# A two-layer decoder step on eight cores: new load order in front, other mixing and window steps behind, and other units multiplied in fp32

**Profile.** How to read it: one execution, slowest core, us unless ns; L and a number is a source line. 1 busy time by engine, 2 the same in 40 slices (tenths; PEclk the granted TensorE clock), 3 DMA queues, 4 the chain that set the end, 5 groups by cost and what they waited for, 6 DMA issues and landing times.

```text
span 276.9 us, 4292 instructions; the slowest of 8 cores (267.2 to 276.9 us)
## 1 busy us (share of the span) xinstructions
PE 235.1 (85%) x1702; PEld 156.8 (57%) x1702; DVE 141.1 (51%) x292; ACT 88.5 (32%) x126; POOL 128.0 (46%) x151
## 2 busy tenths in 40 slices
PE   7496399999999999978998899296279699987995
PEld 5495399999534443428655593192067295442451
DVE  1544534646475995540381514745885515433572
ACT  2114001203878644001316718209110113313330
POOL 8810016982397498059921727949923700000000
PEclk9889588888888888885866668668758778885788
DMA  3999999998849380399999707649800000000001
GB/s 99 330 267 222 352 338 318 335 354 278 296 135 321 150 302 6 89 347 285 210 276 337 250 0 237 218 135 331 271 26 1 0 2 2 0 2 0 0 2 38
DMA packets 9492, 49.58 MB, mean 179 GB/s; under 512 B 1560, under 2 KB 2586, under 8 KB 4091
## 3 DMA queue, kind: packets, MB, share of 16 engines
q1 hardware_dynamic: 9228, 48.47, 54.2%
q0 software_dynamic: 240, 0.79, 1.7%
HBM read 48.99 MB, written 0.26 MB: 178 GB/s over the span
## 4 chain that ended last, share of the span: by engine, by line
PE 68%; DVE 14%; DMA 9%; issue 3%; ACT 3%; SPq 2%; DVEq 0%
PE psum L479 17%; PE psum L490 12%; DMA scratch<-in_ctx_t 9%; PE psum L616 5%; PE psum L654 5%; PE psum L498 5%; PE psum L854 4%; PE psum L564 3%; PE psum L880 3%; PE psum L463 2%; PE psum L747 2%; DVE ybuf L1133 1%; DVE scratch L1464 1%; PE psum L770 1%; PE psum L791 1%
## 5 line engine op out<-in xcount | busy, mean ns | idle before, releaser
L1622 POOL TENSOR_TENSOR low<-ring 128x512 bf16<-128x512 f32 x80 | 83.7, 1078 | 81.2 <-DMA ring<-in_weights 62.5
L888 ACT ACTIVATE scratch<-psum 128x512 bf16<-128x512 f32 (+4 forms) x25 | 13.3, 545 | 58.7 <-PE psum L575 20.7
L479 PE MATMUL psum<-yT,ring 128*128 128x128 bf16 x320 | 26.1, 255 | 2.4 <-ACT yT L888 1.6
L479 PEld LDWEIGHTS psum<-yT,ring 128*128 128x128 bf16 x320 | 24.3, 117 | 3.9 <-issue 2.1
L498 PE MATMUL psum<-yTf,ring 128*128 128x128 f32 x192 | 25.8, 302 | 0.8 <-ACT yTf L888 0.8
L498 PEld LDWEIGHTS psum<-yTf,ring 128*128 128x128 f32 x192 | 25.3, 217 | 1.1 <-DMA ring<-in_weights 1.0
L1622 POOL TENSOR_TENSOR scratch<-ring 128x512 bf16<-128x512 f32 x16 | 19.2, 1226 | 5.4 <-DMA ring<-in_weights 5.4
L616 PE MATMUL psum<-scratch 100*128 100x512 f32 x32 | 19.2, 699 | 0.0
L490 PE MATMUL psum<-ring,scratch 128*128 128x512 bf16 x48 | 13.8, 433 | 3.8 <-DVE scratch L1346 2.1
L564 PE MATMUL psum<-win,scratch 128*100 128x128 f32 x64 | 9.8, 328 | 7.2 <-DMA scratch<-in_ctx_t 7.2
L463 PE MATMUL psum<-ident,ybuf 128*128 128x128 f32 x20 | 4.2, 350 | 12.9 <-DVE ybuf L1133 9.7
(11 more groups left out here) (226 smaller groups left out, 432.5 us busy)
## 6 DMA issues: line engine op xcount, KB each, us to landing
ring<-in_weights SPq DMA_DIRECT2D x36, 1024.0 KB, 8.6
scratch<-in_weights SPq DMA_DIRECT2D x6, 1024.0 KB, 14.2
scratch<-in_ctx SPq DMA_DIRECT2D x2, 800.0 KB
scratch<-in_ctx_t SPq DMA_DIRECT2D x2, 800.0 KB, 20.9
X<-in_x SPq DMA_DIRECT2D x1, 256.0 KB, 3.3
win<-in_gamma SPq DMA_DIRECT2D x1, 256.0 KB, 6.1
win<-in_wkv SPq DMA_DIRECT2D x1, 256.0 KB, 9.4
tokens<-ybuf SPq DMA_DIRECT2D x1, 256.0 KB, 2.0
```

The lines of the kernel that those rows point to most:

```text
L479: ins = pe.matmul(bank[:, sl], w[:, k, sl], x[:, k, :], start=at + m + k == 0 and part != 1, stop=at == 2 and m == KC - 1 and k == KC - 1 ...
L888: return act.activation(dst, src, ACT.Copy)
L1622: ins = pool.tensor_tensor(low_of(unit)[:, k], whole(unit)[:, k], high_of(unit)[:, k], ALU.subtract)
```

**Starting point.**

| what | number |
|---|---|
| median of 3 runs, without profile | 260.22 us (258.95 to 260.89) |
| profiled span, slowest core (no other time is given for that execution) | 276.9 us |
| spans of the 8 cores | 267.2 to 276.9 us |
| mean granted clock of the 8 cores | 0.770 to 0.806 |
| busy: TensorE, VectorE, ScalarE, GpSimd | 235.1, 141.1, 88.5, 128.0 us |
| TensorE busy in 0 to 10, 10 to 20, 20 to 30 us | 5.29, 9.22, 5.03 us |
| DMA moved, mean rate | 49.58 MB, 179 GB/s |
| GpSimd idle ahead of its subtractions | 81.2 us, 62.5 of them for a weight unit |
| VectorE share of the chain that ended last | 14% |
| front ends, tail begins (last output matmul of the front) | 120.9 us |

**Task.**

```python
x = x + L0_xattn(layernorm(x), ctx, mask)     # 16 heads over 1601 context rows, plus a gated feed-forward part:
                                              #   out = attn @ Wout + (silu(xn @ Wff1_gate) * (xn @ Wff1_a)) @ Wff2
x = x + L0_attn(layernorm(x))                 # causal attention, 16 heads of 32, 64 tokens
x = x + L0_ffn(layernorm(x))                  # token shift: xk = mu_k*x + (1-mu_k)*x_prev, xr likewise;
                                              #   sigmoid(xr @ W_r) * (relu(xk @ W_k)**2 @ W_v)
x = x + L1_xattn(layernorm(x), ctx, ids)      # window of 3 gathered context rows per token, two softmaxes (j and i)
x = x + L1_attn(layernorm(x))                 # block attention, 16 heads
x = x + L1_ffn(layernorm(x))                  # gelu(x @ ternary(W_fc)), layer norm, @ ternary(W_proj)
# ternary(W) = sign(W/g) * min(round(|W/g|), 1), g = mean(|W|) + 1e-6
```

**Change tried.**

- Loads: the context tail is laid out on its own (`tail_t`, 6.4 KB in a row for a partition) and loaded right behind the two query units; the small loads move from SyncE's queue to ScalarE's; the scale `gamma` is applied as a column after the transpose.
- The fp32 units are now two query units and the first three `ffa` units; all others that aren't ternary are split by GpSimd. The second ternary matrix (`proj`) is loaded ahead of the output units; its sums and most of its ternary form are made in the front.
- Layers: the normed tile is transposed in bf16, high and low part apart, in halves; the products with the high part come first. Scores are one fp32 product instead of three bf16 ones. The token shift is made by shifted reads of a transposed tile on VectorE, no longer by matmuls with shift matrices. The window layer handles j, then i, so that each one's VectorE work stands beside the other's matmuls. The sums of the last layer's ternary matrix (`four`) move from the second attention to the point behind the first. Two layer norms only subtract the mean, and the root is applied later.

```diff
-UNITS += [("ff2", 0)] + [("fc", i) for i in range(4)]
-UNITS += [("ff2", i) for i in range(1, 4)] + [("xo", i) for i in range(2)]
+UNITS += [("fc", i) for i in range(4)] + [("ff2", i) for i in range(4)]
+UNITS += [("proj", i) for i in range(4)] + [("xo", i) for i in range(2)]
 UNITS += [("a0", n) for n in "qkvo"] + [("mix", n) for n in "krv"]
-UNITS += [("proj", i) for i in range(3)] + [("win", "qj"), ("proj", 3)]
-UNITS += [("win", n) for n in ("qi", "kj", "ki", "vj", "vi", "out")]
+UNITS += [("win", n) for n in ("qj", "kj", "qi", "ki", "vj", "vi", "out")]
...
-DIRECT = [("q", 0), ("q", 1), ("ffg", 0), ("ffa", 0), ("ffa", 1), ("ffg", 3), ("ff2", 0), ("xo", 0), ("xo", 1)]
+DIRECT = [("q", 0), ("q", 1), ("ffa", 0), ("ffa", 1), ("ffa", 2)]
...
-    start = [("ffg", 0), ("kv", 0, TAIL, 0, 0), ("ffa", 0), ("kv", 1, TAIL, 1, 1), ("kt", 0, TAIL, 0, 0), ("ffg", 1),
-             ("kt", 1, TAIL, 1, 1), ("ffa", 1)]
+    start = [("kv", 0, TAIL, 0, 0), ("kv", 1, TAIL, 1, 1), ("q1",), ("ffg", 0), ("kt", 0, TAIL, 0, 0), ("ffa", 0),
+             ("kt", 1, TAIL, 1, 1)]
...
+    gsum, gamma, thr, *tern = TERNARY_STEPS[1]
+    return (start + scores + SUMS[0][1:2] + [("table",)] + SUMS[0][2:3] + values + SUMS[1] + [("ff2", 0), ("olow", 0), ("ff2", 1), ("olow", 1), ("ff2", 2)]
+            + [gsum, ("ff2", 3), gamma, thr] + tern[:2] + [("sign", 1, 2), ("sign", 1, 3), ("xo", 0), ("xo", 1)])
...
             def turn_y(name):
-                bank = take(("y", name))
-                pe.wait_ge(y_ready, LAYERS.index(name) + 1)
-                turned(bank, ybuf).then_inc(banks.ready(("y", name)), 1)
+                for half in range(2):
+                    bank = take(("y", name, half), False).bitcast(BF16)
+                    pe.wait_ge(y_ready, y_count(name, half))
+                    for k in (2 * half, 2 * half + 1):
+                        sl = slice(k * P, (k + 1) * P)
+                        ins = pe.transpose(bank[:, sl], high_part(ybuf)[:, sl], ident_high)
...
-                            for i, (lq, lk) in enumerate(((0, 0), (0, 1), (1, 0))):
-                                ins = pe.matmul(bank[half, keys], qT[lq][f, m, t], kT[lk][f, m, t], start=n == 1 and i == 0,
+                            ins = pe.matmul(bank[half, keys], qf[f, m, t], kf[f, m, t], start=n == 1,
...
-                if n == 1:
-                    bank = take("four")
-                    for c in range(FC):
-                        ins = pe.matmul(bank[0:4, :], lnT[:, c, :], ternary[:, 4 + c // 4, c % 4, :], start=c == 0, stop=c == FC - 1)
...
-            for i, x in enumerate("kr"):
-                for m in range(KC):
-                    pe.matmul(mixed[i][:, sl], ybuf[:, sl], shift[:], start=m == 0, stop=False)
-                for m in range(KC):
-                    ins = pe.matmul(mixed[i][:, sl], y_mu[:, i, sl], step[:], start=False, stop=m == KC - 1)
+            for half in range(2):
+                for k in (2 * half, 2 * half + 1):
+                    ins = pe.transpose(bank[:, k * P:(k + 1) * P], ybuf[:, k * P:(k + 1) * P], ident[:])
...
+                for k in (2 * half, 2 * half + 1):
+                    ins = dve.tensor_tensor(step[:, k], moved[:, k, :, 1:S + 1], moved[:, k, :, 0:S], ALU.subtract)
+                mix(0, 2 * half)       # step * mu_k + moved
+                mix(0, 2 * half + 1).then_inc(mix_high, 1)
...
+            def centre(c, bank):
+                c.link(dve.bn_stats(stats, bank))
+                c.link(dve.bn_aggr(mv, stats))
+                for half in range(2):
+                    dve.tensor_scalar(ybuf[:, sl], bank[:, sl], mv[:, 0:1], None, ALU.subtract).then_inc(y_ready, 1)
...
-                if key == ("ffg", 0):
-                    for b in range(NB):
-                        sp.dma_start(cN[b][0:R], a["ctx"][...]).then_inc(nat_in[b], 16)
-                    sp.dma_start(cT[0][:, :, 0:4 * R], a["ctx_t"][0][:, :, s0:s0 + CHUNK]).then_inc(ctx_in[0], 16)
+                if key == ("q", 1):
+                    for b in range(NB):
+                        sp.dma_start(cT[b][:, :, 0:4 * R], a["tail_t"][b].rearrange("p (k n) -> p k n", k=KC)).then_inc(ctx_in[b], 16)
+                    for b in range(NB):
+                        sp.dma_start(cN[b][0:R], a["ctx"][...]).then_inc(nat_in[b], 16)
```

More of the change, by code:

```diff
@@ L83, with places @@
 LOWS, CONTEXT_LOWS = 4, 1
-def places(units, few, more, kept=()):
+def places(units, few, more):
     order, out, last = list(range(few)), {}, {}
@@ L94, in places @@
         place = order.pop(0)
-        if key not in kept:
-            order.append(place)
+        order.append(place)
         before = last.get(place)
@@ L134, in steps_short @@
             values.append(("pv", b, TAIL, b, kt, half, n - 2, kt == 0, kt == 3))
-    wide = [("ffg", 2), ("ffa", 2), ("ffg", 3), ("ffa", 3)]
+    wide = [("ffg", 1), ("ffa", 1), ("ffg", 2), ("ffa", 2), ("ffg", 3), ("ffa", 3)]
     scores = weave(scores, wide, 3)
[L138 to L143, removed]
+    scores.insert(scores.index(("ffg", 3)), SUMS[0][0])
+    low_hidden = [("hlow", i) for i in range(4)]
+    gsum, gamma, thr, *tern = TERNARY_STEPS[0]
+    values = values[:2] + SUMS[0][3:] + [("shift", 1, 1)] + values[2:4] + low_hidden[:2] + values[4:6] + [gsum, gamma, thr]\
+        + values[6:8] + tern[:1] + low_hidden[2:] + values[8:12] + tern[1:2] + values[12:16] + tern[2:3] + [("window",)] + values[16:20] + tern[3:] + values[20:]
+    gsum, gamma, thr, *tern = TERNARY_STEPS[1]
+    return (start + scores + SUMS[0][1:2] + [("table",)] + SUMS[0][2:3] + values + SUMS[1] + [("ff2", 0), ("olow", 0), ("ff2", 1), ("olow", 1), ("ff2", 2)]
+            + [gsum, ("ff2", 3), gamma, thr] + tern[:2] + [("sign", 1, 2), ("sign", 1, 3), ("xo", 0), ("xo", 1)])
 def steps_full():
-    order = [(n, i) for i in range(4) for n in ("ffg", "ffa")] + [("hlow", i) for i in range(1, 4)] + [("ff2", 0)] + SUMS\
-        + TERNARY_STEPS + [("ff2", i) for i in range(1, 4)]
+    order = [("q1",)]
     n, g = 0, 0
@@ L165, in steps_full @@
         g += len(tiles)
-    return order + [("window",), ("xo", 0), ("xo", 1)]
+    order += [("olow", 0), ("olow", 1)]
+    order += [(n, i) for i in range(4) for n in ("ffg", "ffa")] + [("hlow", i) for i in range(4)] + SUMS[0] + TERNARY_STEPS[0]
+    return order + [("ff2", i) for i in range(4)] + SUMS[1] + TERNARY_STEPS[1][:5] + [("sign", 1, 2), ("sign", 1, 3), ("window",), ("xo", 0), ("xo", 1)]
 def weave(many, few, lead):
@@ L642, in narrow @@
                         pe.wait_ge(hid_ready, i + 1)
-                        xT = hid[:, 4 * i:4 * i + 4, :]
                     else:
                         pe.wait_ge(o_normed, 2 * NB - 1 + i)
-                        xT = oT[:, 4 * i:4 * i + 4, :]
-                    if key in LOWERED:
-                        quarter = slice(4 * i, 4 * i + 4)
+                    quarter = slice(4 * i, 4 * i + 4)
+                    if which == "ff2":
                         ins = product(psum[:, 7], key, (hid_high[:, quarter], hid_low[i]),
-                                      (lambda: None, lambda: pe.wait_ge(hid_low_ready, i)), first=False, last=False)
+                                      (lambda half: None, lambda: pe.wait_ge(hid_low_ready, i + 1)), first=False, last=False)
                     else:
-                        for k in range(KC):
-                            ins = pe.matmul(psum[:, 7], xT[:, k, :], whole(key)[:, k, :], start=False, stop=key == ("xo", 1) and k == KC - 1)
+                        ins = product(psum[:, 7], key, (oT_high[:, quarter], oT_low[:, quarter]),
+                                      (lambda half: None, lambda: pe.wait_ge(o_low_ready, i + 1)), first=False, last=i == 1)
                     ins.then_inc(acc_used, 1)
@@ L710, in attention @@
                 n = BLOCKS[name]
-                v_bank = take((name, "v"), False)
-                pe.wait_ge(rows_loaded, 16)
-                row(v_bank, 0, 2 * n + 1, True)
                 waits = turn_y(name)
                 for x in "qk":
-                    bank = take((name, x))
+                    bank = take((name, x), False)
                     wait_loaded(pe, (name, x))
                     turned_product(bank, (name, x), yT, waits).then_inc(banks.ready((name, x)), 1)
-                wait_loaded(pe, (name, "v"))
-                product(v_bank, (name, "v"), yT, waits, first=False).then_inc(banks.ready((name, "v")), 1)
+                    waits = waits[:2]
                 for r in range(4):
@@ L736, in attention @@
                             keys = slice(S * (NB * (m // 2) + b), S * (NB * (m // 2) + b) + S)
-                            for i, (lq, lk) in enumerate(((0, 0), (0, 1), (1, 0))):
-                                ins = pe.matmul(bank[half, keys], qT[lq][f, m, t], kT[lk][f, m, t], start=n == 1 and i == 0,
-                                                stop=i == 2 and (n == 1 or m >= KC - 2 and b == NB - 1))
```

(137 more changed lines are left out.)

427 lines of the change are left out of this document (238 added, 189 removed).

**Estimate beforehand.** It took TensorE as the bound up to about 121 us, then a chain of six dependent layers; 12 us in the front and 22 in the tail made 34 profiled, 32 unprofiled, so 260.2 became 228 us (217 to 241).

**Effect.** The kernel now needs 4.4% more time.

The changed kernel takes 272.39 us (median of 4 runs, 271.12 to 273.55) where the kernel before takes 260.56: a ratio of 1.044, with an interval of 1.037 to 1.050. It is slower by about 12 us. A repetition on another chip gave 273.58 against 260.01 us, 1.051 (1.046 to 1.057).

A forecast was written before the change was run, and what follows sets the result against it.

The forecast's parts named there:

- The second matrix in the front: Front: making the second ternary matrix there uses VectorE and ScalarE and gives back perhaps 2 us of the gains.
- strongest way to the other side: Front: second ternary matrix holds ring places and VectorE, output weights come late, 265 us; chance of slower 0.03.
- 6 us of gains: Tail: preloaded tables, halves, scores in one product and the root off the chain in two layers gain 6 us.
- first keys near 18 us, 10 us gained: Start of the front: turned context loaded behind two weight units, so TensorE's idle time goes, about 10 us.
- TensorE sets the pace up to 121 us: Front: TensorE is the bound up to about 121 us of the profile, once the context has come.
- Output units split instead of in fp32: Front: two output units gain 2.1 us, the other units leaving fp32 about as much, 4 us together.
- Predicted gain 22 us: Layers behind the front: mixing 4, window layer 8, moved row of matmuls 4.3 and smaller changes 6 us.
- gained 5.6 of 8: Window layer: ternary work and the queue behind it leave the chain, more VectorE work overlaps matmuls, 8 us.
- instead of gaining 4: Token mixing: the shift takes about 3 us by transposes, copies and VectorE products instead of 6.7, gaining 4 us.
- said to move to an idle place: Tail: the row of 16 matmuls, 4.3 us, leaves its place at 233.43 us for an idle one.
- multiplied by 0.94: Whole kernel: unprofiled runs take 0.94 of the profiled span, so 34 us of gains become 32 us.

The follow-up runs named there:

- the second profile: The kernel before, unchanged, profiled again; its cores 4 to 7 had a TensorE clock of 0.879 to 0.911 and took 250.7 to 258.3 us.

**Why the prediction was wrong.**

It forecast 228 us, 217 to 241; the kernel takes 272, against 260.6 before.

**The main cause of the loss.** The changed kernel loads the second ternary matrix ahead of the attention's two output units and makes most of it in the front. Loads stand in one queue, and the place of an output unit comes free only when VectorE has made a unit of the first ternary matrix. So on one core the output weights were asked for at 106.4 us and landed at 112.8, GpSimd still had to split them, and the front ended at 128.6; by the median of the cores it ended at 125.6 us instead of 112.9. With the second matrix loaded and made behind the front instead, it ended at 115.7, and the kernel took 262.2 us instead of 272.4. With the context rows loaded in the earlier order as well it took 260.7 where the changed kernel took 273.6 on the same chip. The move was taken back as a whole, so the runs don't part the share of the loads from that of the sums and ternary operations. The chain gives an estimate: the outputs were ready for their product at 113.0 us, the product takes 3.8 when the weights are there, and the front ended at 128.6 on that core, so 128.6 - 113.0 - 3.8 = 11.8 us were waits for loading and splitting. About 4 of them lie in the split itself. GpSimd needs 1.0 us for a subtraction; the two that ran beside the second matrix's ternary operations on VectorE took three times that, and the eight for the output units took 12.1 us, from 112.9 to 125.0, instead of 8 (timelines of VectorE and GpSimd):

```profile
115.99 6.12 DVE L1268 SCALAR_TENSOR_TENSOR ternary<-scratch,small,ternary 128x2048 bf16<-128x2048 f32 x2 [2.23 <-ACT ternary L946]
```

```profile
116.89 3.09 POOL L1726 TENSOR_TENSOR low<-ring 128x512 bf16<-128x512 f32 x1
119.94 3.08 POOL L1726 TENSOR_TENSOR low<-ring 128x512 bf16<-128x512 f32 x1
```

**What is left of the front's loss.** The front can be cut where VectorE has normalised the attention output. That was at 104.8 us in the kernel before and at 109.2 in the changed one (medians), and the front ended 8.1 and 16.6 us later. With the second matrix behind the front it was 109.4, and the end came 5.3 us later. So what that edit gave back lies behind this point, and the 4.4 us before it stayed, also with the context rows loaded first (109.6). A part of them can be read in the code and the timelines: the change moved the last ternary operation of the first matrix from behind the normalisation to between its two halves, where it takes 2.35 us on all cores of the changed kernel. No run moved it back alone, so what it costs isn't shown.

**The second matrix in the front was priced at 2 us.** This is the step that failed first, and the term that cost most: 9.9 us of the front came back when it was taken out, 3.2 of the first attention and 1.6 of the mixing, at a price of 2.5 us in the second attention and 3.5 in the last layer. The prediction named the very mechanism (places of the ring and VectorE held, weights for the output units late) as its strongest way to the other side, at 265 us, and gave a slower kernel a chance of 0.03. The change itself held the warning: four units with three passes each, two on ScalarE and one on VectorE, were put into the queue ahead of two that the chain waits for.

**The first attention**, counted under 6 us of gains, lost 5.9. The last ternary operation on VectorE took 11.6 us (8.6 to 13.6 on the eight cores) instead of 2.35, since GpSimd was subtracting without a pause. With GpSimd made to wait there it took 2.35 us again and the attention 31.4 us instead of 35.3; the mixing behind it then took 21.3 instead of 19.9, and the kernel 267.8. The Trainium skill, page "SBUF — State Buffer", section "Who interferes with whom", says that a VectorE instruction with two inputs in SBUF contends with a GpSimd instruction that reads SBUF; the ternary operation has two such inputs, and this trace agrees, 11.6 us beside the subtractions and 2.35 without. The rest of the loss, 29.4 to about 32 us, fits the v product, moved behind the scores. In the kernel with the second matrix behind the front the softmax ended on VectorE at 137.2 us, and TensorE, still at the v product, the row and the residual, began the transposes at 139.7; in the kernel before it stood ready and waited for VectorE. That is 2.5 us by the timeline; no run moved the v product alone.

**The start: "first keys near 18 us, 10 us gained".** The turned context did come earlier, but its matmuls began only at 24.1 us, behind TensorE's work for the two query units, and ended at 31.3. And the keys also need the statistics of the natural rows, which are now loaded last, at 33.3 us, and a root, three of whose operations took 0.96 us each beside GpSimd instead of 0.17. First use of the keys: 41.7 us, against 38.5 before. With the rows loaded first it was 34.3 to 35.8 us on the eight cores, far from 18 still. The order of both loads decides, not the first of them. Timelines of VectorE, changed kernel and then the kernel before:

```profile
37.70 0.96 DVE L1179 TENSOR_TENSOR small<-small 100x8 f32<-100x8 f32 x1
38.70 0.96 DVE L1180 TENSOR_TENSOR small<-small 100x8 f32<-100x8 f32 x1
```

```profile
33.30 0.17 DVE L1119 TENSOR_TENSOR small<-small 100x8 f32<-100x8 f32 x1
33.50 0.17 DVE L1120 TENSOR_TENSOR small<-small 100x8 f32<-100x8 f32 x1
```

**"TensorE sets the pace up to 121 us".** This is the deeper fault. When the keys came about 5 us earlier, the front ended only 0.5 us earlier by the medians, and 2 us earlier among the cores on which TensorE was granted 0.50 of its clock between 75 and 80 us. The first profile of the kernel before, at a clock of 0.77, let TensorE look like the bound of the whole front; at 0.88 its chain from 89.9 to 105 us is VectorE.

**Output units split instead of in fp32.** The size was too low and still nothing came of it. The prediction counted 2.1 us for the two output units. Where the weights were ready, 8.8 us of fp32 matmuls became 3.8, with 1.2 us of VectorE ahead for the low part of the outputs, which fp32 doesn't need: 3.8 us gained. In the changed kernel the weights weren't ready. With these two units in fp32 and all else as changed, the front was 122.3 us instead of 125.6, as late weights are better used unsplit.

**The layers behind.** Predicted gain 22 us, measured about 1 (142.0 to 141.0). The window layer gained 5.6 of 8. The last layer gained 2.6 and the second attention 0.7. The token mixing lost 1.6 instead of gaining 4. Of the shift itself little was to be had: from the first of its matmuls to the first of the mixing it took 5.3 us before, and from the transposes at 168.3 to the mixing matmuls at 173.2 it takes 4.8 now. And the row of 16 matmuls, 4.3 us in the second attention before and said to move to an idle place, stands on the chain behind the first attention now (chain of waits, changed kernel, core 5):

```profile
162.10 1.64 PE psum L523 x4
163.74 4.59 PE psum L826 x16
...
169.22 1.73 DVE scratch L1527 x2
170.97 2.06 DVE scratch L1516 x2
173.17 4.28 PE psum L508 x48
```

In the kernel with these matmuls elsewhere the mixing took 18.3 us again. Part of them hides behind the layer norm; the rest doesn't.

**The scale.** Sums were made in a profile of 276.9 us and multiplied by 0.94. The cores of that profile were short of clock, and its rows don't scale alike. A split unit took 3.15 us there at a granted clock of 0.81 and 2.70 in the second profile at 1.00. The two output units in fp32 had 0.81 in both profiles and took 8.42 and 8.82 us. VectorE's steps kept their length, such as 0.71 us for the statistics of a layer norm in both. One factor can't serve all three.

**What to carry to other kernels.**

Where all loads stand in one queue, look at each unit that moves ahead of one that the chain waits for, and at who frees its place: a slow pass on a side engine becomes a wait for weights, and a split behind a late load is paid in full. Ask of a moved operation not only whether its engine is idle there but what stands behind it on that engine and what GpSimd does at that time. And hold the granted clock of a profile against those of the timed runs before its busy shares are taken for a bound.

**What was not expected of the hardware.**

A VectorE operation with two inputs in SBUF didn't wait for one instruction of GpSimd, but for a whole run: begun at 149.78 us, it ended 2.16 us after the last of the subtractions, at 159.22. In the front the same two took turns: a ternary operation begun at 83.20 us, just behind the start of a subtraction, took 3.15 us, and the next subtraction, begun at 84.17, took 3.08 us instead of 1.0. The Trainium skill, page "SBUF — State Buffer", section "SBUF: two separate sides", says that whichever of the two starts first gets the shared pair of ports for the whole instruction and the other blocks; the turns in the front agree with it, while the 9.4 us of the standstill are nine instructions long. What sets the two cases apart, no run here shows.

Small operations suffer too: three of 100x8 elements took 0.96 us each instead of 0.17 beside GpSimd, about the length of one of its subtractions.
